# A mixture-of-experts block: expert results weighted and gated on chip and added to the output by accumulating indirect transfers

**Profile.** One profiled execution on the slowest core, in us unless ns is written; L12 is line 12 of the kernel. 1 busy time (PEld: TensorE's weight loads), 2 busy tenths in 40 slices (PEclk: granted clock), 3 DMA queues, 4 the chain that ended last, 5 costly groups with the idle time before them and its releaser, 6 DMA issues. The chain is left out here.

```text
span 1264.8 us, 30754 instructions
## 1 busy us (share of the span) xinstructions
PE 1066.0 (84%) x7411; PEld 800.4 (63%) x7411; DVE 925.1 (73%) x2651; ACT 960.0 (76%) x3475; POOL 932.4 (74%) x1294
## 2 busy tenths in 40 slices
PE   3699999999999999999999999999617999978820
PEld 2277787777777777777777777777603455446710
DVE  2887888788887788888888887775434667666645
ACT  3798888888887888888888888886306889867843
POOL 2877778888888888888888888887561676666544
PEclk8799999999999999999999999999757999999975
DMA  8400000000000000000000000000024322111156
GB/s 260 115 13 4 6 8 16 13 15 11 12 17 13 11 13 11 13 17 13 11 14 11 16 15 11 13 12 20 14 64 137 100 87 82 62 62 57 45 195 211
DMA packets 50418, 57.47 MB, mean 45 GB/s; under 512 B 7772, under 2 KB 38351, under 8 KB 50292
## 3 DMA queue, kind: packets, MB, share of 16 engines
q1 hardware_dynamic: 32628, 34.57, 9.0%
q0 software_dynamic: 8640, 16.87, 3.8%
q10 hardware_dynamic: 9024, 4.72, 1.2%
HBM read 33.08 MB, written 23.97 MB: 45 GB/s over the span
## 5 line engine op out<-in xcount | busy, mean ns | idle before, releaser
L468 POOL TENSOR_TENSOR roped<-roped,rope_b 128x512 f32<-128x512 f32 x256 | 334.1, 1305 | 87.2 <-DVE rope_b L922 82.2
L653 ACT ACTIVATE squares<-unit 128x128 f32<-128x128 f32 x1024 | 271.7, 295 | 15.2 <-PE unit L1065 11.7
L1323 POOL DMA_INDIRECT y_rows<-y_out,place_y x142 | 153.6, 1082 | 117.3 <-DVE y_out L1424 69.5
L653 ACT ACTIVATION_READ_ACCUMULATOR squares<-unit 128x1 f32 x1024 | 229.3, 227 | 0.0
L908 DVE TENSOR_TENSOR roped<-unit,cos_sb 128x512 f32<-128x512 f32 x256 | 174.1, 680 | 54.6 <-ACT squares L653 53.8
L620 ACT ACTIVATE probs<-scores,rr 128x256 f32<-128x256 f32 x256 | 124.1, 485 | 115.5 <-PE scores L1101 85.3
L922 DVE TENSOR_TENSOR rope_b<-unit,sin_sb 128x512 f32<-128x512 f32 x256 | 173.6, 678 | 0.0
L498 POOL DMA_INDIRECT x_rows<-rows,place x128 | 126.1, 985 | 33.7 <-issue 32.1
L1140 PEld LDWEIGHTS unit<-ident,roped 128*128 128x128 f32 x1024 | 117.9, 141 | 45.4 <-POOL roped L468 16.9
L1140 PE MATMUL unit<-ident,roped 128*128 128x128 f32 x1024 | 135.1, 275 | 12.0 <-ACT k_t L672 6.7
L876 DVE SCALAR_TENSOR_TENSOR acc<-pv,den,acc 128x128 f32<-128x128 f32 x448 | 135.8, 338 | 0.3
(11 more groups left out here) (212 smaller groups left out, 2986.1 us busy)
## 6 DMA issues: line engine op xcount, KB each, us to landing
back<-y_rows SPq DMA_DIRECT2D x16, 512.0 KB, 5.5
tile_x<-x_rows SPq DMA_DIRECT2D x25, 258.0 KB
x_all<-in_L_attn_x SPq DMA_DIRECT2D x32, 128.0 KB, 2.1
out_x<-sums ACTq DMA_DIRECT2D x16, 256.0 KB, 4.3
tile_x<-x_rows SPq DMA_DIRECT2D x21, 129.0 KB
y_rows<-y_out,place_y POOLq DMA_INDIRECT x142
k_t<-in_L_ffn_W SPq DMA_DIRECT2D x2, 1024.0 KB, 9.1
ga_b<-mod_dram SPq DMA_DIRECT2D x32, 64.0 KB, 2.8
```

What stands on the lines that cost most here:

```text
L468: pool.tensor_tensor(out=roped[parity][:, u, heads], in0=roped[parity][:, u, heads], in1=rope_b[:, u % 2, heads], op=ALU.add).then_inc(S[" ...
L653: nc.scalar.activation(squares[:, c * D:(c + 1) * D], UN[0][:, c * D:(c + 1) * D], ACT.Square, accum_out=ssq[parity][:, u * H + c:u * H + ...
L1323: pool.indirect_dma_start(out=y_rows, out_offset=bass.IndirectOffsetOnAxis(ap=place_y[at][:, s:s + 1], axis=0), in_=y_out[at][:, s, :], in ...
```

**Old kernel.**

| | before |
|---|---|
| timed runs, median of 3 (lowest to highest) | 1272.92 us (1269.04 to 1274.82) |
| the profiled execution's own time | 1266.73 us |
| its span in the trace | 1264.8 us |
| busy TensorE, VectorE | 84%, 73% |
| busy ScalarE, GpSimd | 76%, 74% |
| moved by DMA | 57.47 MB, mean 45 GB/s |

**Computes.**

```python
mod = (silu(c) @ wmod).reshape(32, 6, 1, 128)
sa, ca, ga, sb, cb, gb = (mod[:, i] for i in range(6))
ga = (2 * (ga >= 0) - 1) * maximum(abs(ga), 0.25)      # gb likewise
x = x + ga * attention(layernorm(x) * (1 + ca) + sa)   # rms-normed, rotated, causal
h = layernorm(x) * (1 + cb) + sb
scores = softmax(h @ Wr + br)                          # 8 experts, the best 2 are kept
weights = softmax(where(chosen, scores, -inf))
y_e = gelu(h @ W1[e] + b1[e]) @ W2[e] + b2[e]
out = x + gb * sum_e(weights_e * y_e)
```

**Patch.** There is no third stage and no `y_rows`. In the attention stage each batch's `x_all` is stored to the output as soon as it is final. ScalarE writes gb times the weight (128 channels) behind each row that is scattered to `x_rows`, so such a row has 257 columns where it had 129: row, gate, place. The place is now the token's number, the same for both of its rows. In the expert stage VectorE multiplies each result by the gate that came with its row, and GpSimd adds the product to the output rows by an accumulating indirect transfer, again 142 of them. As two tiles can hold rows of the same token, a tile's transfers wait until those of all earlier tiles have landed (`y_added`). VectorE has one more instruction per tile, and a tile's input slot is free only when its gate has been used. The core of the diff, `before.py` to `after.py`:

```diff
     REGION = NTOK + TILE
-    RW = M + 1
-    GROUP = 2
-    GT = GROUP * TT
-    GROUPS = NB // GROUP
+    RW = 2 * M + 1
...
         x_rows = nc.dram_tensor("x_rows", [(E * REGION + SPARE * TILE), RW], F32).ap()
-        y_rows = nc.dram_tensor("y_rows", [K * NTOK, M], F32).ap()
+        out_rows = out.rearrange("b t m -> (b t) m")
         mod_dram = nc.dram_tensor("mod_dram", [NB, 2 * M], F32).ap()
...
             for parity in range(2):
                 sp.dma_start(ga_b[parity][:, :], mod_dram[parity:parity + 1, 0:M].broadcast_to([P, M]))\
                     .then_inc(S[f"ga_in{parity}"], 16)
+            for parity in range(2):
+                sp.dma_start(gb_b[parity][:, :], mod_dram[parity:parity + 1, M:2 * M].broadcast_to([P, M]))\
...
 
-            with sp.Fori(1, NB // 2) as half:
+            ov = out.rearrange("b (t p) m -> p (b t) m", p=P)
+
+            def keep_x2(b):
+                alone(sp, "x2_done", 2 * (b + 1))
+                mine = bass.ds(TT * b, TT)
+                sp.dma_start(ov[:, mine, :], x_all[:, mine, :]).then_inc(S["x2_stored"], 16)
+
+            def load_ga(half, parity):
+                sp.wait_ge(S[f"ga_in{parity}"], 16 * half)
+                sp.dma_start(ga_b[parity][:, :], mod_dram[bass.ds(half * 2 + parity, 1), 0:M].broadcast_to([P, M]))\
+                    .then_inc(S[f"ga_in{parity}"], 16)
+
+            def load_gb(half, parity):
+                alone(sp, "rows_gated", TT * K * (2 * half + parity - 1))
+                sp.wait_ge(S[f"gb_in{parity}"], 16 * half)
+                sp.dma_start(gb_b[parity][:, :], mod_dram[bass.ds(half * 2 + parity, 1), M:2 * M]
+                             .broadcast_to([P, M])).then_inc(S[f"gb_in{parity}"], 16)
+            for half in (1, 2):
                 for parity in range(2):
-                    row = bass.ds(half * 2 + parity, 1)
-
-                    alone(sp, "x2_done", 4 * half + 2 * parity - 2)
-                    sp.wait_ge(S[f"ga_in{parity}"], 16 * half)
-                    sp.dma_start(ga_b[parity][:, :], mod_dram[row, 0:M].broadcast_to([P, M]))\
-                        .then_inc(S[f"ga_in{parity}"], 16)
+                    keep_x2(2 * half + parity - 2)
+                    load_ga(half, parity)
+            with sp.Fori(3, NB // 2) as half:
+                for parity in range(2):
+                    keep_x2(2 * half + parity - 2)
+                    load_ga(half, parity)
+                    load_gb(half - 2, parity)
+            for half in (NB // 2, NB // 2 + 1):
+                for parity in range(2):
+                    if half == NB // 2:
+                        keep_x2(2 * half + parity - 2)
+                    load_gb(half - 2, parity)
 
             fill_tails(sp, 0)
...
@@ -493,6 +516,7 @@
                     b = n - 6
                     alone(pool, "place_ready", b + 1)
                     alone(pool, "rows_tagged", b + 1)
+                    alone(pool, "rows_gated", TT * K * b + K * (t + 1))
                     for j in range(K):
                         at = place[parity][:, t * K + j:t * K + j + 1]
...
                                        op=ALU.mult).then_inc(S["place_k_done"], 1)
+                if ST:
+                    b = n - 6
+                    wait(pool, "first_weight", b + 1)
+                    w = weights[parity]
+                    pool.tensor_tensor(out=w[:, :, 1:2], in0=w[:, :, 0:1],
+                                       in1=e_gap[:, :].rearrange("p (t o) -> p t o", o=1), op=ALU.mult)\
+                        .then_inc(S["second_weight"], 1)
                 if A:
...
@@ -530,20 +561,12 @@
                     pool.tensor_tensor(out=score[:, :, :], in0=e_lg[:, :, :],
                                        in1=e_rec[:, :].rearrange("p (t o) -> p t o", o=1).to_broadcast([P, TT, E]),
                                        op=ALU.mult).then_inc(S["scored"], 1)
+                if A:
+                    add(4)
+                if A:
+                    add(5)
                 if ST:
                     scatter(0)
-                    b = n - 6
-                    wait(pool, "first_weight", b + 1)
-                    w = weights[:, bass.ds(TT * b, TT), :]
-                    pool.tensor_tensor(out=w[:, :, 1:2], in0=w[:, :, 0:1],
-                                       in1=e_gap[:, :].rearrange("p (t o) -> p t o", o=1), op=ALU.mult)\
-                        .then_inc(S["second_weight"], 1)
-                if A:
-                    add(4)
-                if ST:
-                    scatter(1)
-                if A:
-                    add(5)
                 if X:
                     b = n + 1
                     wait(pool, "hhi_done", b + 1)
@@ -558,6 +581,8 @@
                                        in1=top_s[:, :, 0:1], op=ALU.subtract).then_inc(S["gapped"], 1)
                 if A:
                     add(6)
+                if ST:
+                    scatter(1)
                 if RT:
                     b = n - 5
                     oh = one_hot[:, :, :].rearrange("p (t j) e -> p t j e", j=K)
...
@@ -686,6 +711,15 @@
                         nc.scalar.activation(vals[1 - parity][:, t, :, 0:D],
                                              UN[1][:, :].rearrange("p (h c) -> p h c", h=H), ACT.Copy,
                                              scale=1.0 / WS).then_inc(S["vals_ready"], 1)
+                    if ST and h == 5:
+
+                        b = n - 6
+                        alone(act, "second_weight", b + 1)
+                        act.wait_ge(S[f"gb_in{parity}"], 16 * (half - 2))
+                        for t in range(TT):
+                            for j in range(K):
+                                nc.scalar.activation(rows[parity][:, j, t, GATE], gb_b[parity][:, :], ACT.Copy,
+                                                     scale=weights[parity][:, t, j:j + 1]).then_inc(S["rows_gated"], 1)
...
@@ -832,7 +866,8 @@
 
                 def first_weight():
                     wait(dve, "w_den_done", n - 5)
-                    nc.vector.reciprocal(weights[:, bass.ds(TT * (n - 6), TT), 0:1],
+                    wait(dve, "rows_gated", TT * K * (n - 7))
+                    nc.vector.reciprocal(weights[parity][:, :, 0:1],
                                          w_den[:, :].rearrange("p (t o) -> p t o", o=1)).then_inc(S["first_weight"], 1)
 
                 def place_e_step():
...
@@ -1294,42 +1317,32 @@
 
                     i = n + SLOTS - 1
                     at, some = i % SLOTS, size(i)
-                    wait(sp, "places_ready", i - SLOTS + 1)
+                    wait(sp, "y_step", 3 * (i - SLOTS + 1))
                     sp.dma_start(tile_x[at][:, 0:some // P, :], x_rows[bass.ds(first_row(i), some), :]
                                  .rearrange("(p s) c -> p s c", p=P)).then_inc(S[f"tile_in{at}"], 16)
                     fetch(i + 1)
-                    if SLOTS <= i < SLOTS + GATE_STEPS:
-                        few = slice((i - SLOTS) * NB // GATE_STEPS, (i - SLOTS + 1) * NB // GATE_STEPS)
-                        sp.dma_start(gb_all[:, few, :], mod_dram[few, M:2 * M].rearrange("(o b) m -> o b m", o=1)
-                                     .broadcast_to([P, NB // GATE_STEPS, M])).then_inc(S["gates_in"], 16)
             tiles(body)
-            for k in range(SLOTS):
-                sp.wait_ge(S[f"y_stored{k}"], stored(NT - 1 - (NT - 1 - k) % SLOTS))
-            yv = y_rows.rearrange("(n p g j) m -> n p g j m", p=P, g=GT, j=K)
-            for n in range(GROUPS):
-                wait(sp, "mix_done", GT * (n - CB + 1))
-                sp.dma_start(back[n % CB][:, :, :, :], yv[n]).then_inc(S[f"back_in{n % CB}"], 16)
+            sp.wait_ge(S["y_added"], 16 * rows_to(NT) // P)
 
         @block.gpsimd
         def _(pool):
+            pool.wait_ge(S["x2_stored"], 16 * NB)
+
             def body(n, live):
                 _, _, _, _, BACK = live
                 if BACK:
 
                     i = n - 2
                     at = i % SLOTS
-                    wait(pool, "y_step", 2 * (i + 1))
+                    wait(pool, "y_step", 3 * (i + 1))
+                    wait(pool, "y_added", 16 * rows_to(i) // P)
                     for s in range(size(i) // P):
                         pool.indirect_dma_start(
-                            out=y_rows, out_offset=bass.IndirectOffsetOnAxis(ap=place_y[at][:, s:s + 1], axis=0),
-                            in_=y_out[at][:, s, :], in_offset=None, bounds_check=K * NTOK - 1, oob_is_err=False)\
-                            .then_inc(S[f"y_stored{at}"], 16)
+                            out=out_rows,
+                            out_offset=bass.IndirectOffsetOnAxis(ap=place_y[at][:, s:s + 1], axis=0),
+                            in_=y_out[at][:, s, :], in_offset=None, bounds_check=NTOK - 1, oob_is_err=False,
+                            compute_op=ALU.add).then_inc(S["y_added"], 16)
             tiles(body)
-            for n in range(GROUPS):
```

(90 more changed lines are left out.)

3 lines of the change are left out of this document (removed).

**Outcome.** Run time went up by 17.0%.

| | before | after |
|---|---|---|
| timed runs, median of 10 (lowest to highest) | 1270.20 us (1266.44 to 1279.69) | 1490.20 us (1472.05 to 1506.49) |
| ratio, 95% interval | | 1.170 (1.165 to 1.174) |
| span of the profiled execution | 1264.8 us | 1485.0 us |
| first transfer of the expert results issued | 974.5 us | 1103.7 us |
| last one issued, end of the instruction | 1214.9 us | 1482.4 us |

The kernel became 17% slower. The ratio is taken between the means of the runs in the fast state, which leaves out two of the ten runs after (1502.79 and 1506.49 us). First the page of the kernel after: busy tenths in 40 slices (37.1 us each), then the group of the accumulating transfers (count | busy us, mean ns | idle before, releaser).

The account below looks back on a forecast made before the run. Bounds before: TensorE with ScalarE beside it in the expert tiles, then a combine stage without TensorE. Sum 974.5 + 10 + 307 + 1 = 1292.5 us of span, hence about 1300 us timed, range 1250 to 1370.

Parts of the forecast that it names:

- the expert stage's chain: Expert stage: each tile's transfers wait until every earlier one has landed; 201 us of issue and gaps + 106 = 307 us.
- the predicted 28 us: Whole kernel: predicted span of 1292.5 us, 28 us over the 1264.8 us before; chance of slower 0.68.
- the predicted sum: Span of the whole kernel: 974.5 + 10 (attention) + 307 (chain) + 1 = 1292.5 us.
- ScalarE's gate work: Attention: four activations per batch at about 0.295 us, 1.2 us x 32 = 38 us, of which about 10 us counted.
- TensorE is the fullest engine there: Attention: the reason given for counting only about 10 us of ScalarE's 38 us.
- its landing: Chain: each of 46 tiles pays its last transfer's landing, 2.3 us (plain at most 1.3, unsupported extra 1.0), 106 us.
- this step decides: Expert stage: the landing per tile settles faster or slower; even is 201 + 46 x 1.7 us.
- the gain: End of the kernel: the combine stage after the last scatter, some 50 us in which TensorE does nothing, goes away.
- The issue term: Expert stage, GpSimd: 142 issues cost 153.6 us, with 47.8 us of issue gaps, about 201 us in all.

**Why the prediction was wrong.**

The forecast was a little slower, with the expert stage's chain to blame: each tile's transfers wait until all earlier ones have landed. The measured ratio is 1.170 (1.165 to 1.174), 220 us of span, some eight times the predicted 28 us. Of the 192 us by which the span passed the predicted sum, 119 are in attention and 73 in the chain.

- **The main cause was not in the sum.** Of the 220 us, 129 are lost in attention, where the prediction counted 10 us, all of it ScalarE's gate work. It did not read the moved lines of GpSimd's program. The change puts the four scatters of each batch behind the sixth and the seventh of eight rope additions (GpSimd's part in rotating q and k, which TensorE then transposes), because they now wait for the gates. Those scatters had filled the time in which GpSimd would have waited for VectorE; after, GpSimd idles there (1.77 and 1.37 us in one batch of its timeline) and the scatters hold up the last two additions, so TensorE's transposes wait 2.6 us per batch for GpSimd where they had no such wait. With the order alone moved in the kernel before, the first expert result was issued 112.4 us later and the kernel took 1364.83 us against 1260.08 (ratio 1.083, 1.077 to 1.090). With the old order put back in the changed kernel, ScalarE's work kept and the weighting left out, 112.6 us came back and it took 1376.0 us.
- **ScalarE's gate work was too small in the sum, but a side matter.** The prediction took 38 us of work, at 0.295 us for one activation, and 10 us of cost. One took 0.424 us, 54 us in all. With this work taken out of the changed kernel the first expert result was issued 23.8 us earlier, and 105 of the 129 us stayed. Between the changed kernel and its form without the chain, which both keep the work, it moved by 16.6 us, so whether the cost was nearer to 10 us or to 24 stays open.
- **"TensorE is the fullest engine there" was the wrong question.** From 300 to 800 us TensorE's busy time fell from 471 to 438 us, ScalarE's from 412 to 372 and GpSimd's from 427 to 371, while a batch took 31.5 us in place of 26.9. After the change the loop was bound by an order of hand-overs between GpSimd, VectorE and TensorE, and a place in that order had no price in a table of busy times.
- **The chain was the right mechanism, and its landing came out near by luck.** The prediction took 2.3 us per tile and said that this step decides. It measured 2.53 us, 116 us for 46 tiles against 106. But the 2.3 were at most 1.3 for a plain scatter and a guessed 1.0 for accumulation. With plain scatters in the same chain a tile paid 2.25 us, so accumulation added only 0.28: one part was too small and the other too large. Why a link of plain scatters takes more than the 1.3 us stays open. With the chain taken out, and each result added to a row of its own, the expert stage fell from 381 to 288 us. That the chain outweighs the gain holds without the main cause: with the old order put back, the kernel took 1376.0 us against 1271.08 for the kernel before on the same chip.
- **The issue term was mis-sized.** The prediction kept the plain scatter's 153.6 us for the 142 issues. Accumulating ones took 233.1 us, 1.641 us each. With plain scatters in the same chain they took 1.169 us and the stage 301.5 us. So accumulation is dear on GpSimd's side (67 us) and not in the landing (13 us), the reverse of what was assumed. With 233 us in place of 154, the prediction's own terms give 387 us for the chain (233 + 48 + 106), near the measured 381 (233 of issue, 32 of gaps within tiles, 116 of landings).
- **The gain was right:** 49.9 us from the end of the last issue to the end of the kernel became 2.6.

The stage's two costs also add up to more than each alone: the chain alone cost 61 us and accumulation alone 48, but both together 141. Each alone is in part hidden by GpSimd's waiting for results within the stage, some 39 us in the kernel before, and those are there only once. The two prices alone are good to some 16 us: the unchanged expert stage took 240.4 us in one kernel and 224.6 in another that differed from it in attention alone.

The chain itself cannot simply be dropped while both of a token's results go to one row. The Trainium skill, "DMA: Bandwidth & Descriptors", section "Rules for kernel authors", says that an accumulating transfer reads its destination and writes it later, that a write landing in between is lost, and that the earlier transfer's semaphore has to be waited for. No run here lets two of them meet on a row, so nothing here shows it. The Trainium skill, "DMA: Bandwidth & Descriptors", section "Anatomy of one DMA — SWDGE (gpsimd) path", puts most of a transfer's fixed cost of about 2 us in the receipt from the target memory. The trace agrees in size: between the end of a tile's last issue and the next tile's first, 2.5 us pass in the median of the 45 links of the chain (1.99 to 4.88 us). What part of that is the receipt, no run here shows.

**What to carry to other kernels.**

When an instruction gets a new wait and moves down in its engine's order, read that engine's timeline at both places: what idle time it filled at the old one, and which instructions stand behind it at the new one. Four scatters of 1 us each, harmless where GpSimd would have waited anyway, cost 112 us over 32 batches in front of two additions that TensorE waits for. Price an accumulating indirect transfer by its own issue time (1.64 us here, against 1.17 for a plain one in the same chain), and where transfers must follow one another, count a landing for each link (2.5 us here). Two costs that hide in the same idle time are to be counted together, not each against all of it.

**What the runs showed of the hardware.**

- The issue of an accumulating indirect transfer of 128 rows occupies GpSimd for 1.557 us in the median, of a plain one 0.984 us, in the kernel after and the same kernel with plain scatters in its chain. The queue that carries them showed 26592 packets with accumulation and 10688 without, for the same 25.26 MB: 112 packets more for each of the 142 transfers. The queue with accumulation, then without:

```profile
q0 software_dynamic: 26592, 25.26, 9.3%
```

```profile
q0 software_dynamic: 10688, 25.26, 5.0%
```

- An issue of either kind sometimes takes longer, in a regular way: in nearly every one of the fourth to the 21st tile one of the four issues took 2.11 us beside 1.56 with accumulation, 1.96 beside 0.98 without. What holds it was not tried.
- From 300 to 800 us, in the attention stage, the granted clock fell from 1.00 to 0.94 when TensorE began to wait 2.6 us per batch, and was 0.99 again with the old order. With only the order moved in the kernel before, batches at a clock of 1.00 took 29.5 us against 26.9 before, and those at 0.89 to 0.95, in part at the lower of TensorE's two levels, 31.7 us in the mean. Of the 4.2 us that a batch lost in the mean, some 1.6 came with the lower clock.
